# Where eight gate units are summed, and three smaller moves, in a one-core attention and FFN kernel

### What does this kernel compute?

```python
def bit_linear(x, w, b):
    gamma_x = jnp.clip(jnp.max(jnp.abs(x), axis=-1, keepdims=True), 1e-05, None)
    scale_x = 127.0 / gamma_x
    x_dq = jnp.clip(jnp.round(x * scale_x), -128.0, 127.0) / scale_x
    ...
    gamma_w = jnp.clip(jnp.mean(jnp.abs(w)), 1e-05, None)
    w_dq = jnp.clip(jnp.round(w / gamma_w), -1.0, 1.0) * gamma_w
    ...
def _L0_xattn_ref(hidden_q, kv_c, Wq, w_kc_q, w_kc_kv, W_qr, W_kr, Wo):
    q_big = jnp.einsum('bshk,hkq->bshq', (hidden_q @ Wq.T).reshape(b, s, H, K), w_kc_q)
    kv_rope = kv_c * cos[None] + _rotate_half(kv_c) * sin[None]
    scores = jnp.einsum('bhsr,bhlr->bhsl', q_big @ W_qr, kv_rope @ W_kr)
    attn = jax.nn.softmax(scores, axis=-1)
    ctx_c = jnp.einsum('bhsl,bld->bhsd', attn, kv_rope)
    out = jnp.einsum('bhsd,hkd->bshk', ctx_c, w_kc_kv).reshape(b, s, H * K) @ Wo.T
def _L0_ffn_ref(x, gate_w, gate_b, val_w, val_b, out_w, out_b):
    return bit_linear(_silu(bit_linear(x, gate_w, gate_b)) * bit_linear(x, val_w, val_b), out_w, out_b)
x = x + jnp.tanh(g_xattn[0]) * _L0_xattn_ref(_layernorm(x), ctx_512, ...)
x = x + jnp.tanh(g_ffn[0]) * _L0_ffn_ref(_layernorm(x), ...)
```

### Which lines change?

All eight gate units are now loaded before attention and summed in V, by ScalarE (one whole unit in each of pairs 0 to 3) and VectorE (two half units in each). The four added units lie where the query weights of heads already used in G were, each loaded after 4 more heads are through G; this place is that of high and low parts of V for batches 0 and 1, so the high part of pair 4 waits for all twelve sums. The sums in attention start with the out matrix and end two tiles sooner. The high parts of x tiles 0 and 1 are written by GpSimd in place of ScalarE. Heads 0 and 1 of Wo are turned in three portions (behind heads 1, 2 and 4 of G) in place of two. The first transfer of w_kc_kv is issued from ScalarE's queue, so that cq of pair 1 is issued one transfer sooner.

```diff
 TURNED = (0, 1, 2, 3, 9, 10, 11, 12, 13, 14)
-NS = 2 + 2 * TB
+NS = 2 * TB
 NG = 4
...
         unit_p = raf[:, 6144:8192].rearrange("p (s n) -> p s n", s=2)
-        first_units = [vaf[:, 9216 + 2048 * u:10240 + 2048 * u] for u in range(NG)]
+        first_units = [vaf[:, 1024 + 2048 * u:2048 + 2048 * u] for u in (4, 5, 6, 7, 0, 1, 2, 3)]
         ternary = raf[:, 8704:9728].bitcast(BF16).rearrange("p (s n) -> p s n", s=2)
...
         rsum = sb("rsum", [P, 2, H], F32)
-        wsum = sb("wsum", [P, NM, NU + NG // 2], F32)
+        wsum = sb("wsum", [P, NM, 3 * NG], F32)
         gam = sb("gam", [P, 4, NM], F32)
...
         u_sum, u_gsum, u_gam = sem("u_sum"), sem("u_gsum"), sem("u_gam")
-        l_gs, s_gs = [sem(f"l_gs{u}") for u in range(NG)], sem("s_gs")
+        l_gs, s_gs = [sem(f"l_gs{u}") for u in range(NU)], sem("s_gs")
         l_xn = sem("l_xn")
...
-            return (GATE, t + 2) if t < 2 else (MATS[(t - 2) // TB + 1], (t - 2) % TB)
+            return MATS[t // TB + 1], t % TB
...
-            return NU + NG // 2 if m == GATE else NU
+            return 3 * NG if m == GATE else NU
...
                 h = slice(2 * FIRST[i], 2 * FIRST[i + 1])
-                sp.dma_start(wckv_sb[:, h, :], Wckv[h].rearrange("h k d -> k h d")).then_inc(l_wckv[i], 16)
                 if i:
+                    sp.dma_start(wckv_sb[:, h, :], Wckv[h].rearrange("h k d -> k h d")).then_inc(l_wckv[i], 16)
                     sp.dma_start(wkr_sb[:, h, :], Wkr[h].rearrange("h d r -> d h r")).then_inc(l_wkr[i], 16)
...
             sp.wait_ge(s_kvT, 1)
-            for u in range(NG):
+            for u in range(NU):
+                if u >= NG:
+                    sp.wait_ge(g_done, 8 * (u - NG + 1))
                 sp.dma_start(first_units[u].rearrange("p (a d) -> p a d", a=2), gw_u[u]).then_inc(l_gs[u], 16)
...
             rstd(1, 1)
+            for t in range(2):
+                pool.wait_ge(a_xn, t + 1)
+                if t:
+                    pool.wait_ge(l_xn, 16)
+                pool.tensor_copy(early_parts[:, 0, :], xn).then_inc(a_xTh, 1)
             for t in range(NT):
...
             act.dma_start(cos_sb, cos_t[0:P]).then_inc(l_cos, 16)
+            act.dma_start(wckv_sb[:, h, :], Wckv[h].rearrange("h k d -> k h d")).then_inc(l_wckv[0], 16)
             act.dma_start(wkr_sb[:, h, :], Wkr[h].rearrange("h d r -> d h r")).then_inc(l_wkr[0], 16)
...
                 act.wait_ge(v_done, 2 * j + f + 1)
-                if j == NG and f == 1:
-                    act.wait_ge(s_gs, 3 * NG // 2)
+                if j == NG:
+                    act.wait_ge(s_gs, 3 * NG)
                 act.activation(VA[:, 2 * f:2 * f + 2, 0, j, :], v_bank(j, f)[:, :, :], ACT.Copy,
...
                 act.wait_ge(a_xn, t + 1)
-                if t == 1 or t > 3:
-                    act.wait_ge(l_xn, 16 * (t if t == 1 else t - 1))
-                act.activation((x_parts if t > 2 else early_parts)[:, 0, :], xn, ACT.Copy).then_inc(a_xTh, 1)
+                if t > 3:
+                    act.wait_ge(l_xn, 16 * (t - 1))
+                act.activation(x_parts[:, 0, :], xn, ACT.Copy).then_inc(a_xTh, 1)
...
                 v_high_part(j, 1)
-                if j in (0, 2):
-                    u = j // 2
+                if j < NG:
+                    u = (0, 1, 4, 5)[j]
                     act.wait_ge(l_gs[u], 16)
-                    act.activation(first_units[u], first_units[u], ACT.Abs, accum_out=wsum[:, GATE, u:u + 1]).then_inc(s_gs, 1)
-                if j in (1, 3):
-                    x_part(j // 2)
+                    act.activation(first_units[u], first_units[u], ACT.Abs, accum_out=wsum[:, GATE, j:j + 1]).then_inc(s_gs, 1)
...
                 m, n = sum_source(t)
-                k = 2 * n + i + sum_columns(m) - NU
+                k = 2 * n + i
                 act.wait_ge(l_us[i], 16 * (t + 1))
...
                     mm.then_inc(g_done, 1)
-                if h in (2, 4):
+                if h in (1, 2, 4):
                     for e in range(2):
-                        turn_wo(e, (range(DM - 1), (DM - 1,))[h // 4])
+                        turn_wo(e, (range(2), (2,), (3,))[h // 2])
...
-                pe.wait_ge(u_sum, 4 + 2 * TB * b)
                 if b:
+                    pe.wait_ge(u_sum, 2 * TB * b)
                     pe.wait_ge(u_gam, b)
                 else:
-                    pe.wait_ge(s_gs, 3 * NG // 2)
+                    pe.wait_ge(s_gs, 3 * NG)
                 n = sum_columns(MATS[b])
...
-                u, half = NG // 2 + n // 2, slice(512 * (n % 2), 512 * (n % 2) + 512)
+                u, half = (2, 3, 6, 7)[n // 2], slice(512 * (n % 2), 512 * (n % 2) + 512)
                 dve.wait_ge(l_gs[u], 16)
-                dve.tensor_reduce(wsum[:, GATE, NG // 2 + n:NG // 2 + n + 1], first_units[u][:, half], X, ALU.add,
+                dve.tensor_reduce(wsum[:, GATE, NG + n:NG + n + 1], first_units[u][:, half], X, ALU.add,
                                   apply_absolute_value=True).then_inc(s_gs, 1)
...
                     stats(j, j)
+                if j < NG:
+                    half_sum(2 * j)
                 v_low_part(j, 1)
...
                 if j < NG:
-                    half_sum(j)
+                    half_sum(2 * j + 1)
             v_low_part(NJ - 2, 0)
```

### What does the profiler show before the change?

How to read it: one execution, slowest core, us unless ns; L and a number is a source line. 1 busy time by engine, 2 the same in 40 slices (tenths; PEclk the granted TensorE clock), 3 DMA queues, 4 the chain that set the end, 5 groups by cost and what they waited for, 6 DMA issues and landing times.

```text
span 467.4 us, 7040 instructions
## 1 busy us (share of the span) xinstructions
PE 454.8 (97%) x2284; PEld 222.1 (48%) x2298; DVE 390.4 (84%) x725; ACT 296.4 (63%) x419; POOL 127.5 (27%) x199
## 2 busy tenths in 40 slices
PE   7998999999999999999999999999999999999996
PEld 6776784334444444544434444444444444444442
DVE  2378797768968999999898988999998988888784
ACT  3666997875666888886777546544554555555441
POOL 0000000003222222223233312435444444443510
PEclk9999999999999999999999999999999999999999
DMA  8999300258799999979999953353454443333434
GB/s 261 335 389 408 115 1 1 54 172 269 194 250 245 258 321 245 264 161 200 242 214 228 253 138 60 60 71 73 94 103 92 89 88 81 81 81 83 104 69 113
DMA packets 135166, 76.68 MB, mean 164 GB/s; under 512 B 110944, under 2 KB 117600, under 8 KB 134624
## 3 DMA queue, kind: packets, MB, share of 16 engines
q1 hardware_dynamic: 134448, 76.04, 64.4%
q10 hardware_dynamic: 688, 0.26, 0.2%
HBM read 45.61 MB, written 4.19 MB: 107 GB/s over the span
## 4 chain that ended last, share of the span: by engine, by line
PE 71%; DVE 12%; DMA 5%; ACT 4%; SPq 3%; issue 2%; POOL 1%; DVEq 0%; ACTq 0%; POOLq 0%
PE B L1059 18%; PE B L995 16%; PE B L965 12%; PE B L1084 8%; PE B L940 4%; PE B L909 2%; DVE VA L1413 2%; DVE hm L1419 2%; PE B L849 2%; ACT GA L581 2%; PE B L1051 2%; DMA RA<-RA 2%; DMA RA<-GA 1%; PE B L839 1%; SPq L358 1%
## 5 line engine op out<-in xcount | busy, mean ns | idle before, releaser
L1059 PE MATMUL B<-GA,RA 128*128 128x512 bf16 x512 | 116.2, 380 | 0.0
L995 PE MATMUL B<-VA,RA 128*128 128x512 f16 x384 | 85.5, 379 | 2.4 <-DMA RA<-GA 1.7
L965 PE MATMUL B<-GA,RA 128*128 128x512 f16 x384 | 86.1, 379 | 0.3 <-DVE RA L1333 0.3
L1059 PEld LDWEIGHTS B<-GA,RA 128*128 128x128 bf16 x512 | 47.5, 98 | 59.9 <-issue 7.0
L773 ACT ACTIVATE GA<-B,unscale 128x512 f32<-128x512 f32 x64 | 42.9, 685 | 28.6 <-PE B L1059 27.5
L995 PEld LDWEIGHTS B<-VA,RA 128*128 128x128 f16 x384 | 37.1, 98 | 47.8 <-issue 3.5
L965 PEld LDWEIGHTS B<-GA,RA 128*128 128x128 f16 x384 | 37.4, 98 | 46.4 <-issue 2.7
L473 POOL TENSOR_TENSOR RA<-RA,rsum 128x1024 f32<-128x1024 f32 x16 | 34.9, 2179 | 88.0 <-DVE rsum L1351 88.0
L1084 PE MATMUL B<-VA 128*128 128x512 bf16 x242 | 56.8, 379 | 1.2 <-DMA VA<-VA 0.5
L1413 DVE SCALAR_TENSOR_TENSOR VA<-B,unscale,GA 128x512 f32<-128x512 f32 x64 | 46.8, 747 | 11.6 <-PE B L1059 9.0
L1084 PEld LDWEIGHTS B<-VA 128*128 128x128 bf16 x256 | 25.0, 98 | 31.0 <-issue 1.0
(11 more groups left out here) (140 smaller groups left out, 669.9 us busy)
## 6 DMA issues: line engine op xcount, KB each, us to landing
RA<-L_ffn_out_w SPq DMA_DIRECT2D x16, 512.0 KB, 4.5
RA<-L_ffn_val_w SPq DMA_DIRECT2D x16, 512.0 KB, 4.8
RA<-L_ffn_gate_w SPq DMA_DIRECT2D x12, 512.0 KB, 4.1
VA<-L_xattn_Wq SPq DMA_DIRECT2D x4, 1024.0 KB, 11.5
XA<-L_xattn_Wo SPq DMA_DIRECT2D x4, 1024.0 KB, 14.2
XA<-x SPq DMA_DIRECT2D x4, 1024.0 KB, 8.0
out<-XA SPq DMA_DIRECT2D x16, 256.0 KB, 2.2
VA<-L_ffn_gate_w SPq DMA_DIRECT2D x4, 512.0 KB, 16.1
```

Of the source, the lines that this page charges most:

```text
L965: mm = pe.matmul(B01[:, half, :], xnT[:, s, xp, m, :], GA[:, gp, m, b, 512 * half:512 * half + 512], start=(n == 0), stop=(n == 3 * DM - 1))
L995: mm = pe.matmul(B45[s][:, :], probT[:, s, pp, j, :], VA[:, b, vp, j, :], start=(j == 0 and n == 0), stop=(j == NJ - 1 and n == 2))
L1059: mm = pe.matmul(bank, xqT[:, s, m, :], w[:, c // 2, 2 * (c % 2):2 * (c % 2) + 2, :, m, :], start=(first and m == 0), stop=(not first and ...
```

### What were the times without the change?

| | before |
|---|---|
| median of 3 runs | 468.7 us |
| profiled execution, its own time | 469.21 us |
| its span in the trace | 467.4 us |
| TensorE (PE) busy | 454.8 us, 97% |
| VectorE (DVE) busy | 390.4 us, 84% |
| ScalarE (ACT) busy | 296.4 us, 63% |
| GpSimd (POOL) busy | 127.5 us, 27% |
| granted TensorE clock | 9 of tenths (90% or more) in all slices |

### What did the forecast say?

The prediction took TensorE, busy 454.8 of 467.4 us, as the bound. Its terms, -0.4 - 0.3 - 0.2 + 1.7, gave +0.8 us, with some of V's loss perhaps caught up: 469.2 us, range 467.0 to 471.0 us.

### Faster or slower?

Change in run time: +0.41%.

The changed kernel took 470.22 us (median of 16 runs, 468.13 to 471.16) beside 467.96 us for the kernel before on the same chips (16 runs, 467.26 to 470.06). The ratio is 1.0041, 95% interval 1.0029 to 1.0053: slower by 1.9 us (0.0041 of 468 us). The ratios in this text are not the quotients of the medians printed beside them (these two medians differ by 2.3 us); differences between kernels go by the ratios, unless a median is named.

The account below looks back on a forecast made before the run.

Parts of the forecast that it names:

- the main cause: In V: VectorE's four more half sums delay low and high parts that TensorE's products need; V loses 1.7 us.
- the further half sum in pair 1: In V, pair 1: VectorE's extra half sum pushes the low part by about 0.5 us, and the next products wait.
- The sum's wait: In V, pair 4: the high part waits for VectorE's last half sum; the products start 1.2 us later.
- the sooner cq returns 0.4 us: At the start: pair 1's transposes wait 0.49 us for cq; asking one transfer sooner should return 0.4 us.
- The turns of Wo give G 0.3 us: In G: new turns of Wo's first two row blocks fit TensorE's 0.82 us idle time, gaining about 0.3 us.
- The freed transfers of tiles 8 and 9 give 0.2 us: In tiles 8 and 9: 2 MB less to load might shrink TensorE's 1.7 us waits for turned probabilities by 0.2 us.

Follow-up runs that it names:

- the first profile of before: The kernel before, unchanged, in the first of its two profiled executions: 469.21 us, with a span of 467.4 us.
- The first two profiles: The first profiled executions of the kernel before, unchanged, and of the changed kernel: 469.21 us and 470.33 us.

### Why the forecast of practically no change held, and which of its steps did not

The forecast was 469.2 us, +0.8 us, with a range of 467.0 to 471.0; measured were 470.22 us and +1.9 us (interval 1.4 to 2.5 us). The direction and the main cause were right, one step had the wrong sign, and one was probably too small. The kernel is slower mainly because V takes 1.77 us longer. The two misses have opposite signs (about +1.4 and -0.8 us against the forecast); it is in part luck that the number came nearer than its steps.

**The main cause: one order of work in V.** The forecast said that the high part of pair 4 would wait for VectorE's last half sum, as the new units lie in its place, and that V would lose 1.7 us. V lost 1.77 us in the traces. Of these, 1.48 us are that wait: with the last half sum moved ahead of one low part of VectorE, where that engine was idle, and all else kept, V took 53.89 in place of 55.37 us, TensorE's wait of 1.65 us shrank to 0.17 us, and the kernel went from a ratio of 1.0041 to 0.9989 of the time before (467.86 us). The other 0.29 us stayed with that sum moved: TensorE then still waits 0.35 us behind the further half sum in pair 1, a delay that was forecast at 0.5 us and is partly made up one pair later. The sum's wait was forecast at 1.2 us (the end of the sum at 94.65 us, 1.11 and 1.2 us add up to 96.96 and not 97.1 us, which is 1.1 us), and moving the sum was worth 1.5 us. The reason is not the amount of work, as the run with the sum moved has all of it. ScalarE's 3.1 us less work is that of the whole kernel; within V it got two sums of about 1.1 us and gave up two copies of 0.62 us.

**The step that failed: the sooner cq returns 0.4 us.** It costs about 1 us. The forecast took it that a transfer of the query weights for pair 1 (cq, 384 KB), asked for one transfer sooner, lands sooner, and that the transfer sent out of its way, the first w_kc_kv, now issued from ScalarE's queue, has no price. Neither held. Issued at 1.64 in place of 2.14 us, cq landed at 7.0 to 8.4 us in five profiles (mean 7.9), against 7.3 to 8.1 us in three without the move (mean 7.7). w_kc_kv landed at 7.5 to 8.9 us, against 5.5 to 6.7 us in the three with the load on the sync queue. The transposes of the keys, ahead of cq's on TensorE, waited for it 1.20 to 1.57 us in three of the five profiles; there cq had landed 0.2 to 0.6 us before it. In the other two, the changed kernel and the one with the last sum moved, TensorE did not idle for it: its own first transposes ran at the slower pace and ended at about the time of the landing. The start of the latter (39.90 us) also has 0.78 us of waiting for the first cq in it, and six more transposes at the slower pace. With that part alone added to the kernel before, the time was 469.82 beside 468.24 us, ratio 1.0027 (1.0007 to 1.0047), 1.3 us; with it alone taken out of the changed kernel, the ratio fell from 1.0041 to 1.0029, 0.6 us (the intervals, 1.0029 to 1.0053 and 1.0011 to 1.0046, overlap). The mean of the start (until TensorE has waited for the last copies of T, behind all eight pairs) over the profiles is 39.49 us with it and 38.50 us without. Two of the five are of the slowest executions of their kernels; without them the first mean is 39.22 us. The DMA engines were already busy all the time then (share 0.85 to 1.21 as the view counts it, from 2 to 10 us in the first profile of before). That one transfer could then only come sooner at the expense of others fits this, but is argued and not shown; the forecast did not ask it. The Trainium skill, "DMA: Bandwidth & Descriptors", section "Issuing engines are not separate DMA queues", says that transfers issued from ScalarE or the sync engine run interleaved on the same 16 DMA engines and that a second issuer saves only issue time. The traces agree: the second issuer brought the issue of cq 0.5 us forward and its landing not at all. w_kc_kv changed its queue and its place (it now also comes behind cq of pair 1) at once; which of the two made it late, no run separates.

**The turns of Wo give G 0.3 us.** Right: G took 26.87 against 27.13 us where Wo had landed. In two of five profiles with this part the turns waited 0.38 and 0.6 us for Wo, and G took 27.04 and 27.25 us, a gain of 0.1 us and a loss of 0.1 us; the forecast had not priced that.

**The freed transfers of tiles 8 and 9 give 0.2 us.** Probably too small. The waits of TensorE for turned probabilities of the later tiles had a mean of 1.7 us over the four profiles with four gate units summed in V (1.7, 1.0, 1.6, 2.5) and of 0.8 us over the four with all eight summed there (0.6, 1.2, 1.1, 0.4); with the waits for those of the first tiles counted in, the means are 2.0 and 1.4 us. All that lies behind V took 348.0 and 347.0 us in the mean of the same profiles. The times point the same way: with the unit sums alone put back as they were the ratio was 1.0027, and in the changed kernel 1.0041, 0.7 us apart although V differs by 1.77 us, so about 1.1 us came back outside V. But the spread is as large as the difference in the waits, and the intervals of the two ratios overlap (1.0008 to 1.0046 and 1.0029 to 1.0053), so about 1 us is likely and not shown; no run took these loads away alone.

The stages add up to +1.0 (start) - 0.3 (G) + 1.8 (V) - 1.0 (rest) = +1.5 us, which is inside the interval of the measured loss; without the two profiles of slowest executions they give +0.7 - 0.3 + 1.8 - 0.6 = +1.6 us. The first two profiles alone would have misled: they show +0.14 us at the start, since the changed kernel's start was the earliest of the five profiles with the sooner cq.

### What carries over to other kernels?

When data is put where a later result will be written, the last reader of it becomes a gate for that result: place this reader in an idle gap of its engine, and not behind work that only follows the bottleneck; here moving one 0.60 us operation was worth about 1.5 us in its stage. Where the DMA engines are full, asking for one transfer sooner need not land it sooner and can delay another; look for the one whose consumer stands first on the bottleneck engine, and do not judge the outcome by one profile, since start-up transfers scatter by more than such a gain.

### What was not expected of the hardware?

The same 128 KB load landed 3.9, 4.7 and 5.1 us after its issue on the sync queue and 5.8, 6.3, 6.6, 6.9 and 7.2 us on ScalarE's, where it also came behind one more load of 384 KB. That load, issued 0.5 us sooner, took 5.4, 6.2, 6.5, 6.7 and 6.8 us in place of 5.2, 5.5 and 6.0 us, and so landed no sooner.

The pace of the first transposes changes between executions of one program: six took 1.52 us at 5.07 us in one profile of the kernel before, and 0.97 us at 5.72 us in the other, behind the same twelve transposes and a gap of 0.59 us. The granted clock reads 1.00 in both, so that column does not show it. What sets it was not found; with the gap closed by a thirteenth transpose they took 1.49 us. In all five profiles with the sooner cq the six took 1.49 to 1.56 us, in the three others 1.52, 0.97 and 0.96 us; whether the order of transfers has a part in it is not shown.
